# Layer norms taken tile by tile between the drains of the product before them

## What was changed

Nine norms of the main path (one ahead of layer 0's experts, one at each of the starts of layers 1, 2 and 3, three in layer 1's block, of which two stand one behind the other, and one each ahead of the attentions of layers 2 and 3) become TileNorm: the statistics of each half are taken after its drain, in the program of the stage that drains. Some products ahead of them go tile by tile. TurnTiles turns each tile in pairs of chunks and, where a split product follows, rounds and subtracts pair by pair; ahead of the experts, layer 2 and layer 3 ScalarE reads the pair from the bank. The joins' separate additions to X are replaced by additions elsewhere. The warming runs become shorter (18, 26 and 36 matmuls to 8, 12, 14 and 20), and one of 30 is dropped. In layer 2 the graph lane's last drains wait for the mixing lane's result. The last store is made tile by tile. The weight panels' split is now declared behind TurnTiles, which holds the activations' split. The diff, cut:

```diff
+    def tile_by_tile(self, pe):
+
+        x = self.inputs[0][1]
+        for t in range(self.nt):
+            for tiles, panels, _ in self.groups:
+                w = weights(pe, panels[0])
+                fill(pe, tiles[t])
+                for c in range(KC):
+                    mm = pe.matmul(tiles[t].ps[:, 0:COLS], x[:, c, t * P:(t + 1) * P], w[:, c, :], start=(c == 0),
+                                   stop=(c == KC - 1))
+                    if c == 2:
+                        yield 2 * 6 * COLS / 2400
+                mm.then_inc(*tiles[t].filled.by)
+                yield 2 * 6 * COLS / 2400
+
...
+        if self.by_tiles:
+            for t in range(self.nt):
+                for g, (tiles, _, _) in enumerate(self.groups):
+                    yield 4 * 6 * COLS / 2400
+                    eng.wait_ge(*tiles[t].filled.at)
+                    self.drain(eng, t, g, tiles[t].ps[:, 0:COLS]).then_inc(*tiles[t].drained.by)
+                    if self.norm:
+                        self.norm.drained(eng, t, g, tiles[t].drained)
+            return
...
+class TileNorm(Stage):
+
+    time = 4.0
+
+    def __init__(self, lane, k, x, out, eps, small, producer=None, ready=None, tiles_apart=True, combine=None):
+        super().__init__(lane)
+        self.x, self.out, self.eps, self.ready, self.combine = x, out, eps, ready, combine
+        self.tiles_apart = tiles_apart
+        self.stats = small[:, 0:24].rearrange("p (t s n) -> p t s n", t=NT, s=2)
+        self.mv = small[:, 24:28].rearrange("p (t n) -> p t n", t=NT)
+        self.exponent = k.exponents[:, INVERSE_ROOT:INVERSE_ROOT + 1]
+        self.varied, self.normed = [None] * NT, [None] * NT
+        for marks, t in self.turns():
+            marks[t] = lane.mark("V")
+        self.rooted = [lane.mark("P") for _ in range(NT)]
+        self.done = self.normed[-1]
+        if producer:
+            producer.norm = self
+
+    def turns(self):
+
+        if self.tiles_apart:
+            return [(self.varied, 0), (self.normed, 0), (self.varied, 1), (self.normed, 1)]
+        return [(self.varied, 0), (self.varied, 1), (self.normed, 0), (self.normed, 1)]
+
+    def p(self, pool):
+        for t in range(NT):
+            pool.wait_ge(*self.varied[t].at)
+            pool.tensor_tensor(self.mv[:, t, 1:2], self.mv[:, t, 1:2], self.exponent, ALU.pow).then_inc(
+                *self.rooted[t].by)
+            yield self.time / NT
+
+    def drained(self, dve, t, g, mark):
+
+        if self.combine:
+            if g == 0:
+                return
+            self.combine(dve, t, mark)
+            for s in range(2):
+                ins = self.statistics(dve, t, s)
+        else:
+            dve.wait_ge(*mark.at)
+            ins = self.statistics(dve, t, g)
+        if t == 1 and g == 0 and self.tiles_apart:
+            self.normalise(dve, 0)
+        if g == 1:
+            self.lane.step("V", dve, ins)
+            self.lane.step("V", dve, dve.bn_aggr(self.mv[:, t, :], self.stats[:, t, :, :].rearrange("p s n -> p (s n)")))
+            if t == 1 and self.combine:
+                self.normalise(dve, 0)
+            dve.tensor_scalar(self.mv[:, t, 1:2], self.mv[:, t, 1:2], self.eps, None, ALU.add).then_inc(
+                *self.varied[t].by)
+            if t == 1 and not self.tiles_apart:
+                self.normalise(dve, 0)
+
+    def statistics(self, dve, t, s):
+        return dve.bn_stats(self.stats[:, t, s, :], half(self.x, t, s))
+
+    def normalise(self, dve, t):
+        dve.wait_ge(*self.rooted[t].at)
+        dve.tensor_scalar(self.out[:, t, :], self.x[:, t, :], self.mv[:, t, 0:1], self.mv[:, t, 1:2], ALU.subtract,
+                          ALU.mult).then_inc(*self.normed[t].by)
+
+    def v(self, dve):
+        if self.ready:
+            for t in range(NT):
+                for g in range(2):
+                    self.drained(dve, t, g, self.ready[t])
+        self.normalise(dve, 1)
+        dve.wait_ge(*self.normed[1].at)
+        yield self.time
+
+
+class TurnTiles(Stage):
+
+    time = 4.0
+
+    def __init__(self, lane, k, x, out, normed, affine=None, parts=None, after=()):
+        super().__init__(lane)
+        self.k, self.x, self.out, self.normed, self.affine, self.parts = k, x, out, normed, affine, parts
+        self.after = after
+        self.turns = [(t, j, lane.tile("V")) for t in range(NT) for j in range(KC // 2)]
+        self.rounded = [lane.mark("A") for _ in self.turns] if parts else []
+        self.copied, self.split_off = [tile.drained for _, _, tile in self.turns], []
+        if parts:
+            mine = [lane.mark("V") for _ in self.turns]
+            if affine:
+                self.split_off = mine
+            else:
+                self.copied, self.split_off = mine, self.copied
+        self.done = self.copied[-1]
+        self.split = self.split_off[-1] if parts else None
+
+    def t(self, pe):
+        for t, j, tile in self.turns:
+            if j == 0:
+                pe.wait_ge(*self.normed[t].at)
+            fill(pe, tile)
+            for i in range(2):
+                c = 2 * j + i
+                mm = pe.transpose(tile.ps[:, i * P:(i + 1) * P], self.x[:, t, c * P:(c + 1) * P], self.k.ident)
+            mm.then_inc(*tile.filled.by)
+            yield self.time / len(self.turns)
+
+    def place(self, ap, t, j):
+        return ap[:, 2 * j:2 * j + 2, t * P:(t + 1) * P]
+
+    def a(self, act):
+        if self.parts:
+            wait_all(act, self.after)
+            for (t, j, tile), mark in zip(self.turns, self.rounded):
+                if self.affine:
+                    act.wait_ge(*tile.drained.at)
+                else:
+                    act.wait_ge(*tile.filled.at)
+                x = self.turned(t, j, tile)
+                act.activation(self.place(self.parts[0], t, j), x, ACT.Copy).then_inc(*mark.by)
+                yield self.time / len(self.turns)
+
+    def turned(self, t, j, tile):
+        if self.affine:
+            return self.place(self.out, t, j)
+        return tile.ps[:, 0:2 * P].rearrange("p (c n) -> p c n", c=2)
+
+    def low(self, dve, n):
+        t, j, tile = self.turns[n]
+        dve.wait_ge(*self.rounded[n].at)
+        dve.tensor_tensor(self.place(self.parts[1], t, j), self.turned(t, j, tile),
+                          self.place(self.parts[0], t, j), ALU.subtract).then_inc(*self.split_off[n].by)
+
+    def v(self, dve):
+        for n, (t, j, tile) in enumerate(self.turns):
+            dve.wait_ge(*(self.rounded[n] if self.parts and not self.affine else tile.filled).at)
+            if self.affine:
+                for i in range(2):
+                    c = 2 * j + i
+                    ins = self.affine(dve, c, self.out[:, c, t * P:(t + 1) * P], tile.ps[:, i * P:(i + 1) * P])
+            else:
+                ins = dve.tensor_copy(self.place(self.out, t, j), tile.ps[:, 0:2 * P].rearrange("p (c n) -> p c n", c=2))
+            ins.then_inc(*self.copied[n].by)
+            if self.parts and n:
+                self.low(dve, n - 1)
+            yield self.time / len(self.turns)
+        if self.parts:
+            self.low(dve, len(self.turns) - 1)
...
+                if e == 7:
+                    self.norm.drained(dve, t, g, tile.drained)
...
-        joined, joined_norms = [], []
-
-        def join(other, after, eps=1e-5):
-
-            if other is not None:
-                after = [Vector(S, lambda dve, step: dve.tensor_tensor(X, X, other, ALU.add), after=after).done]
-            joined.append(after[-1])
-            n = LayerNorm(S, k, X, XN, eps, small_g, after=after)
-            joined_norms.append(n.done)
-            KeepWarm(S, k, 18 if other is None else 26)
-            return ToFeatures(S, k, XN, copy(XNT), after=[n.done])
-
-        t0 = join(None, [gnn_out.done])
+        def norm_by_tiles(producer, warm, parts=None, after=(), tiles_apart=True, out=XN):
+
+            n = TileNorm(S, k, X, out, 1e-5, small_g, producer=producer, tiles_apart=tiles_apart)
+            KeepWarm(S, k, warm)
+            return TurnTiles(S, k, out, XNT, n.normed, parts=parts, after=after)
+
+        input_chunks = [ap.rearrange("p (c n) -> p c n", c=KC) for ap in input_parts]
+        t0 = norm_by_tiles(gnn_out, 8, input_chunks, [gnn_out.done], tiles_apart=False)
         expert_buffers = SplitBuffers(weight_parts)
         first_experts = PanelParts(S, k, [PANELS["l0_w1"], PANELS["l0_w1"] + 1, PANELS["l0_w2"]], expert_buffers,
-                                   after=[joined[0]]).parts
-        split_x0 = SplitActivation(S, u(2), *input_parts, after=[t0.done])
+                                   after=[gnn_out.done]).parts
...
-                       first_experts, expert_buffers, combined=[picked.done], after=[split_x0.done])
+                       first_experts, expert_buffers, combined=[picked.done], after=[t0.split])
         end = ffn0.done
 
-        def next_norm(after):
-            n = LayerNorm(S, k, X, XN, 1e-5, small_g, after=after)
```

(115 more changed lines are left out.)

7 lines of the change are left out of this document (5 added, 2 removed).

## The computation

```python
def _layernorm(x, axis=-1, eps=1e-05):
    m = jnp.mean(x, axis=axis, keepdims=True)
    v = jnp.var(x, axis=axis, keepdims=True)
    return (x - m) / jnp.sqrt(v + eps)
...
    x = x + _L0_ffn_ref(_layernorm(x, axis=-1)[None], L0_ffn_gate_w, L0_ffn_w1, L0_ffn_b1, L0_ffn_w2, L0_ffn_b2)[0]
    xn = _layernorm(x, axis=-1)
    x = x + _L1_gnn_ref(xn, edge_index, L1_gnn_W, L1_gnn_b) + _L1_mix_ref(xn[None], L1_mix_Wqkv, L1_mix_Wproj, L1_mix_bproj, L1_mix_rand_matrix)[0]
```

## The kernel as it stood

| | |
|---|---|
| time, median of 3 runs | 1614.37 us (1613.69 to 1622.46) |
| the profiled execution's own time | 1621.62 us |
| its span, first to last instruction | 1619.8 us |
| mean granted TensorE clock | 0.948 |
| busy: PE / DVE / POOL / ACT | 91% / 54% / 37% / 28% |
| chain that ended last: PE / issue / DVE / POOL / ACT | 56% / 20% / 16% / 3% / 2% |

### Its profile

The page is one execution under the profiler, slowest core; times in us unless marked ns, Lnnn a source line. Parts: engine busy times, 40 slices in busy tenths (PEclk is TensorE's granted clock), DMA queues, the critical chain, the costliest instruction groups (busy, mean ns, idle before and its releaser), DMA issues.

```text
span 1619.8 us, 17287 instructions
## 1 busy us (share of the span) xinstructions
PE 1480.5 (91%) x6743; PEld 1085.1 (67%) x6743; DVE 878.4 (54%) x1458; ACT 460.3 (28%) x863; POOL 599.2 (37%) x364
## 2 busy tenths in 40 slices
PE   6998987899999999999998888889999988997998
PEld 3575654676778866689976758555657856664775
DVE  5542979992039999462425641743226674465314
ACT  0002654541037755245300012400211130341112
POOL 0000977780029988189600035300003930001442
PEclk9999998799999999989999599999998999998999
DMA  4334322423344435263403043014434111322300
GB/s 183 146 107 130 95 97 59 140 104 141 122 132 151 156 107 215 99 252 118 195 1 156 1 169 125 11 63 161 175 127 146 40 41 48 148 69 83 153 0 20
DMA packets 30465, 181.75 MB, mean 112 GB/s; under 512 B 4640, under 2 KB 5152, under 8 KB 13736
## 3 DMA queue, kind: packets, MB, share of 16 engines
q1 hardware_dynamic: 30384, 180.64, 31.1%
HBM read 167.25 MB, written 0.79 MB: 104 GB/s over the span
## 4 chain that ended last, share of the span: by engine, by line
PE 56%; issue 20%; DVE 16%; POOL 3%; ACT 2%; DMA 2%; SPq 1%; DVEq 0%; ACTq 0%; POOLq 0%
PE bank L535 15%; PE bank L426 7%; DVE arena L1171 4%; PE bank L341 4%; PE bank L342 4%; PE bank L343 4%; PE bank L1088 3%; PE bank L583 3%; DVE arena L1194 2%; PE bank L2822 2%; POOL later_weight_low L295 2%; PE bank L877 1%; PE bank L1974 1%; PE bank L1771 1%; PE bank L1792 1%
## 5 line engine op out<-in xcount | busy, mean ns | idle before, releaser
L535 PE MATMUL bank<-panel,arena 128*128 128x384 f32 x1248 | 428.1, 494 | 5.8 <-DVE arena L2328 2.3
L1153 POOL TENSOR_TENSOR arena<-arena 128x1536 f32<-128x1536 f32 (+1 forms) x96 | 322.9, 3390 | 221.6 <-ACT arena L1123 220.8
L535 PEld LDWEIGHTS bank<-panel,arena 128*128 128x128 f32 x1248 | 238.7, 193 | 159.5 <-issue 8.3
L426 PE MATMUL bank<-arena,panel 128*128 128x256 f32 x1044 | 251.1, 385 | 5.4 <-DVE arena L2646 1.9
L1123 ACT ACTIVATE arena<-bank 128x512 f32<-128x512 f32 x384 | 203.5, 601 | 138.9 <-PE bank L1088 80.4
L426 PEld LDWEIGHTS bank<-arena,panel 128*128 128x128 f32 x1044 | 199.4, 193 | 40.6 <-DMA panel<-in_panels 2.3
L1171 DVE TENSOR_REDUCE arena<-arena 128x32 f32<-128x2048 f32 x96 | 219.5, 2286 | 4.4 <-POOL arena L1153 1.1
L684 POOL TENSOR_TENSOR small_g<-small_g,exponents 128x2 f32<-128x2 f32 (+1 forms) x12 | 15.3, 1277 | 511.0 <-DVE small_g L740 510.9
L1088 PE MATMUL bank<-gate_pairs,gate_stack 128*128 128x512 f32 x384 | 157.4, 502 | 23.5 <-ACT arena L1123 13.3
L295 POOL TENSOR_TENSOR later_weight_low<-panel,later_weight_high 128x384 fp32r<-128x384 f32 x108 | 118.4, 1132 | 52.9 <-ACT later_weight_high L289 52.9
L1088 PEld LDWEIGHTS bank<-gate_pairs,gate_stack 128*128 128x128 f32 x384 | 75.0, 199 | 62.2 <-ACT arena L1123 16.7
(11 more groups left out here) (371 smaller groups left out, 2260.5 us busy)
## 6 DMA issues: line engine op xcount, KB each, us to landing
panel<-in_panels SPq DMA_DIRECT2D x128, 1152.0 KB, 7.0
row_pair<-in_rows SPq DMA_DIRECT2D x15, 384.0 KB, 6.6
row<-in_rows SPq DMA_DIRECT2D x12, 384.0 KB, 5.8
gate_stack<-query_high SPq DMA_DIRECT2D x32, 96.0 KB, 2.2
gate_stack<-query_low SPq DMA_DIRECT2D x32, 96.0 KB, 2.1
gate_stack<-node_high SPq DMA_DIRECT2D x16, 192.0 KB, 2.7
gate_stack<-node_low SPq DMA_DIRECT2D x16, 192.0 KB, 3.2
arena<-in_x SPq DMA_DIRECT2D x2, 768.0 KB, 4.6
```

The source lines that it names most:

```text
L426: mm = pe.matmul(ps, w[:, c, o * P:(o + 1) * P], x[:, c, :], start=start, stop=stop)
L535: mm = pe.matmul(ps, x[:, c, t * P:(t + 1) * P], w[:, c, :], start=start, stop=stop)
L1153: pool.tensor_tensor(z, z, q, ALU.mult).then_inc(*self.multiplied[i].by)
```

## Measured

New time over old: 0.9939, so faster.

| | before | changed |
|---|---|---|
| time, median of 13 runs each | 1617.88 us (1613.69 to 1626.24) | 1609.52 us (1605.29 to 1611.31) |
| ratio changed / before | | 0.9939, 95% interval 0.9927 to 0.9951 |
| span of the profiled execution | 1619.8 us | 1608.9 us |
| mean granted TensorE clock | 0.948 | 0.942 |

A forecast was written before the change was run, and what follows sets the result against it. TensorE was taken to wait for VectorE at each norm. From 1614.4 us, a gain of 11.8 and a cost of 9 (6 double norm, 3 experts) gave 1611.6; predicted 1611 us, range 1599 to 1621.

The forecast's parts named there:

- within 0.5%: Whole kernel: time within 0.5% of the kernel before, chance 0.57; faster by over 0.5% had 0.31.
- Three plain norms, 2.1 us each: Three plain norms: only the last half's statistics and last tile's normalisation stay behind the last drain, saving 6.3 us in all.
- Layer 3's join, 4 us: Join of layer 3: the 1.76 us join add goes as well as the norm's work, 4 us saved.
- Layer 2's join, nothing: Join of layer 2: loses its add, but its first weight panel comes later, so no gain was taken.
- Layer 1's norm ahead of its last product, and the store, 1.5 us: Second norm of layer 1, as the forecast called it, and the halved last store: 1.5 us saved together.
- Panels rounded behind the chunks at the double norm, a cost of 6 us: Double norm: panels queue behind chunks on ScalarE, product 3 us later, plus 3 us for a low-clock start.
- The same order at the experts, a cost of 3 us: Experts: chunks ahead of panels on ScalarE move the first product, at about 694, by 3 us.
- The case for "slower": Late panels starve the experts through their stage and the low clock follows more shortened warming runs: 1624 us; slower, chance 0.12.
- The case "the panels are not what ends the wait": Waits at split products: if the weight panels do not end the wait, 1600 us; no separate chance given.

The follow-up runs named there:

- the kernel with the long warming run at the double norm: Changed kernel with a warming run of 52 matmuls put back between the turned tiles and layer 1's first product: 1614.49 us, ratio 0.9955 to the kernel before.
- the kernel with the panels ahead everywhere: Changed kernel with the first weight panels' split declared ahead of TurnTiles at all four split products behind norms: 1614.25 us, ratio 0.9958 to the kernel before.

## Afterwards

### Why the prediction came out as it did

The forecast was 1611 us with 1599 to 1621, a gain of 3.4 us on a kernel before of 1614.4; measured were 1609.5 us, but against 1617.9 us for the kernel before, so the gain is 9.9 us, three times the forecast. That 1611 lies so near to 1609.5 is luck: the sum started from a time 3.5 us too low, and its gain was 6.5 us too small. The likeliest case named was "within 0.5%", and it ended faster by 0.61%, to which 0.31 had been given.

**The main cause.** The kernel is faster because statistics and normalisation of all but the last half tile are done while TensorE still makes the product. With this work kept back behind the last drain and all else as changed, the kernel took 1628.9 us, 0.48% more than the kernel before where the changed one has 0.61% less: some 16 to 18 us, more than the whole gain, of which 15.5 us are seen in the waits. The additions taken off the two joins are the second part: alone they made the kernel before 4.9 us faster (3.1 to 6.8). Between these two kernels lies what the change gives back, 12.7 us, and 9.7 of them stand in the waits: 4.0 at the double norm, 2.4 at layer 3's join, 2.0 at the experts, 1.3 at layer 2's join, 0.6 at the third norm of layer 1, less 0.6 gained at the three starts of layers. Which of pairwise split, order on ScalarE and shortened warming runs takes how much at each place was not separated.

**Three plain norms, 2.1 us each.** Right in mechanism, too small: they gave 2.62, 2.78 and 2.76 us. The sum took the turn of the tiles to start where it did; it starts a tile earlier, so the copies no longer wait 0.6 us for it.

**Layer 3's join, 4 us: norm and addition.** The wait gave only 2.06 us, and with the joins alone changed it was already 1.9 us shorter. The norm's part was eaten by the gates' product behind it, here in the kernel before and then in the changed one:

```profile
1498.63 2.85 PE L1538 MATMUL bank<-narrow,arena 128*128 128x8 f32 x24 [1.15 <-DVE arena L2626]
```

```profile
1487.72 5.29 PE L1716 MATMUL bank<-narrow,arena 128*128 128x8 f32 x24 [2.56 <-DVE arena L920]
```

The warming run ahead had been cut from 26 matmuls to 8. Here and at the experts this product took 5.29 us in all six traces with the short run and the chunks turned in pairs, and 2.85 in both with the long run and the plain turn; which of the two lowers the clock was not tried.

**Layer 2's join, nothing, since its first weight panel comes later.** This step failed: the wait became 2.8 us shorter, and the joins alone give the whole of it (3.0 us). The panel does come later, rounded from 1231.97 on instead of 1229.29, and its subtraction ends the wait of the changed kernel at 1240.1. But in the kernel before the product had started only at 1243.61, behind the input's split and a gates' product at the low clock (5.30 us). There was slack, and the sum left it out. The panel does take the norm's part: moving the norm's work gave 1.0 us here instead of 2.3 to 2.6.

**Layer 1's norm ahead of its last product, and the store, 1.5 us.** This norm (the third of the layer's block) gave 1.67 us and the store 1.08 (19.08 instead of 20.16 us from the last product's start to the end). But the product behind that norm ran at a granted clock of 0.69 instead of 0.84 and took 11.08 instead of 9.72 us, which took most of the norm's part back. In a second execution of the changed kernel the same was seen, in the kernel with the long warming run at the double norm not. Of the last stretch's 2.65 us the 1.6 beside the store were not laid to a cause.

**Panels rounded behind the chunks at the double norm, a cost of 6 us.** The chain was right step by step: last chunk rounded near 961.7 (forecast 963.2), panel rounded, subtraction, first matmul at 969.8 (forecast 972), at the low clock. The size was not: 1.3 us plus 2.4 of clock, 3.9 us at the third panel's rounding, and only 2.4 us at the end of the stretch behind it. That is the largest miss. One term was left out: with the subtraction out of the way VectorE is faster. The second normalisation took 0.68 us per tile in the changed kernel and 1.34 with the panels put ahead, where GpSimd subtracted beside it. That the order costs this wait is shown: with the panels put ahead it was 5.3 us shorter.

**The same order at the experts, a cost of 3 us.** The size was right (2.5), and the first panel's subtraction is what ends the wait in the changed kernel (at 695.9 us, first product at 696.0). But the order alone is not the cost: with the panels put ahead again the wait did not shrink but grew, from 16.1 to 19.1 us. The third panel lands only at 687.8, the chunks stand behind it, and so does the gates' product, which ran at the low clock; that clock is 2.4 of the 3.0 us. The old kernel was faster than both (13.8), I think because its copies did not wait for ScalarE's rounding; that was not tried.

**The two other cases.** The case for "slower", starved experts, did not come: the experts' stretch took 110.18 us against 109.70. The case "the panels are not what ends the wait", priced at 1600 us, is not what the sum gives without its costs, which is 1602.6 (1614.4 less 11.8).

### What to carry to other kernels

- Where TensorE waits for a norm, count the work behind the last drain, not the norm's whole: moving it between the drains gave 2.3 to 2.6 us at six of eight places, at an unchanged total of VectorE's time (877.2 against 878.4 us). Where a weight panel's subtraction ended the wait, it gave 1.0 us (layer 2's join) or nothing (the experts).
- An engine's queue is served in the order in which it is written. When one work is taken out of a stage and put ahead of another on the same engine, ask for each use which of the two is awaited first. Here panels first made the wait 5.3 us shorter at the double norm and gained nothing at the experts.
- Microseconds saved in a wait are only partly seen in the time when the product behind it then runs at the low clock or waits for its third panel: 5.3 us saved ahead of a product were 1.9 us in the time, by ratios whose intervals overlap.

### What the runs showed of the hardware

VectorE slows down beside GpSimd's subtraction. The normalisation of 768 columns (one tensor operand) took 0.64 to 0.68 us alone, 1.3 us while GpSimd subtracted (2.61 for two in the kernel before at the double norm, the joins of layers 2 and 3, and 1.34 for one in the kernel with the panels ahead; but 1.27 for two at the starts of layers 1 to 3, where GpSimd rests), and the split's subtraction of 256 columns 0.57 against 0.42. The page "GPSIMD Engine Reference" of the Trainium skill says in its section "1. Specifications" that GpSimd shares its SBUF interfaces with VectorE, with contention for VectorE's two-port modes and for instructions with two SBUF inputs. The split's rows agree, also the other way round: where it reads the chunk from PSUM, so that only one input lies in SBUF, 256 columns took 0.42 us while GpSimd subtracted (the experts in the kernel with the panels ahead everywhere). That the normalisation runs in a two-port mode is not shown here.

The low clock moves. Filling 12 us of idle time ahead of a product with warming matmuls gave that product the high clock, and the granted clock fell to 0.83 in the 10 us behind instead of 1.00. The same program's stretch of layer 3 took 133.5 us in one execution and 137.1 in another; its last three windows have granted clocks of 1.00, 0.91 and 1.00 in the first and 0.84, 0.89 and 0.91 in the second. Whether the clock is the whole of the difference is not shown.
